# One score matmul for both node terms, statistics of two graphs at once, and two subtractions of maxima on GpSimd

**Profiler page.** How to read it: one execution, slowest core, us unless ns; L and a number is a source line. 1 busy time by engine, 2 the same in 40 slices (tenths; PEclk the granted TensorE clock), 3 DMA queues, 4 the chain that set the end, 5 groups by cost and what they waited for, 6 DMA issues and landing times.

```text
span 742.2 us, 12091 instructions
## 1 busy us (share of the span) xinstructions
PE 672.6 (91%) x4282; PEld 568.8 (77%) x4313; DVE 558.1 (75%) x1591; ACT 497.8 (67%) x1035; POOL 233.0 (31%) x264
## 2 busy tenths in 40 slices
PE   5999999999999999728889999999999999999763
PEld 3777777777777777517789889988899888989752
DVE  5488888888888887752468888888788788887652
ACT  3576767777777676514466778777787877787542
POOL 0122222222222222210443435534445444455410
PEclk9999999999999999956699999999999999999985
DMA  5303030303030301000000000020000200000000
GB/s 124 86 0 86 1 86 0 86 2 86 1 85 1 86 16 41 1 14 15 0 16 15 3 14 16 15 73 15 2 16 15 72 15 1 15 15 16 15 15 28
DMA packets 45580, 22.48 MB, mean 30 GB/s; under 512 B 3152, under 2 KB 45520, under 8 KB 45520
## 3 DMA queue, kind: packets, MB, share of 16 engines
q1 hardware_dynamic: 44304, 21.70, 10.6%
q10 hardware_dynamic: 1216, 0.00, 0.1%
HBM read 17.51 MB, written 4.19 MB: 29 GB/s over the span
## 4 chain that ended last, share of the span: by engine, by line
PE 62%; DVE 15%; ACT 14%; POOL 5%; issue 2%; DMA 0%; SPq 0%; POOLq 0%; ACTq 0%; DVEq 0%
ACT x L557 6%; PE bank_a L835 6%; PE bank_b L835 6%; PE bank_a L837 5%; PE bank_a L836 4%; PE bank_b L837 4%; PE bank_b L836 4%; POOL rstd L466 4%; DVE nmr L739 2%; DVE top L777 2%; PE bank_b L841 2%; ACT score L588 2%; DVE y L792 2%; PE bank_a L841 2%; ACT prob_t L595 2%
## 5 line engine op out<-in xcount | busy, mean ns | idle before, releaser
L447 POOL TENSOR_TENSOR zh<-z_g,h_t 128x512 f32<-128x512 f32 x32 | 41.2, 1289 | 149.8 <-ACT z_g L532 149.8
L777 DVE TENSOR_REDUCE top<-score 128x4 fp32r<-128x512 f32 x96 | 64.8, 675 | 25.5 <-ACT score L588 24.8
L480 POOL TENSOR_TENSOR x<-x_t,x 128x512 f32<-128x512 f32 x16 | 25.0, 1563 | 146.2 <-DVE x_t L786 146.2
L466 POOL TENSOR_TENSOR rstd<-ve,minus_half 128x4 f32<-128x4 f32 x64 | 64.6, 1010 | 5.0
L520 ACT CAST h_hi<-h_t 128x512 fp32r<-128x512 f32 x32 | 19.8, 619 | 50.1 <-DVE h_t L692 50.1
L470 POOL TENSOR_TENSOR prob_t<-x_t,edge_a_c 128x512 f32<-128x512 f32 x48 | 49.3, 1040 | 10.0 <-ACT x_t L562 10.0
L447 POOL TENSOR_TENSOR zh<-z_g,x_t 128x512 f32<-128x512 f32 x16 | 20.6, 1288 | 98.5 <-ACT z_g L532 98.5
L460 POOL TENSOR_TENSOR ve<-mv,eps 128x4 f32<-128x4 f32 x64 | 12.8, 200 | 92.2 <-DVE mv L732 92.2
L588 ACT ACTIVATE score<-bank_a 128x512 f32<-128x512 f32 x40 | 23.7, 592 | 26.0 <-PE bank_a L925 25.9
L695 DVE TENSOR_TENSOR h_lo<-h_t,h_hi 128x512 fp32r<-128x512 f32 x32 | 22.2, 692 | 21.9 <-ACT h_hi L520 21.9
L588 ACT ACTIVATE score<-bank_b 128x512 f32<-128x512 f32 x40 | 23.7, 592 | 20.7 <-PE bank_b L925 20.7
(11 more groups left out here) (234 smaller groups left out, 2275.7 us busy)
## 6 DMA issues: line engine op xcount, KB each, us to landing
x_in<-in_x SPq DMA_DIRECT2D x8, 512.0 KB, 4.2
typ_in<-in_adj SPq DMA_DIRECT2D x8, 512.0 KB, 5.6
y_all<-in_x SPq DMA_DIRECT2D x8, 512.0 KB, 6.6
typ_in<-in_adj SPq DMA_DIRECT2D x16, 256.0 KB, 3.7
out_x<-score SPq DMA_DIRECT2D x16, 256.0 KB, 2.3
w_raw<-in_L_gnn_w_ih SPq DMA_DIRECT2D x1, 192.0 KB, 3.1
w_raw<-in_L_gnn_weight SPq DMA_DIRECT2D x1, 192.0 KB, 3.3
w_raw<-in_L_gnn_w_hh SPq DMA_DIRECT2D x1, 192.0 KB, 3.3
```

The lines of the kernel that those rows point to most:

```text
L447: nc.gpsimd.tensor_tensor(zh[:, X, :], z_g[:, X, :], old[:, X, :], ALU.mult).then_inc(zh_ready[X], 1)
L466: nc.gpsimd.tensor_tensor(rstd[:, Z, n, :], ve[:, Z, n, :], minus_half[:, :], ALU.pow).then_inc(first_rstd if n == 0 else ln_pool[Z], 1)
L777: V.tensor_reduce(top[:, Z, n, :], g4(score[:, Z, n % H, :]), AX.X, ALU.max).then_inc(top_ready[Z], 1)
```

**Old kernel.**

| | before |
|---|---|
| median of 3 runs | 743.96 us (740.7 to 744.63) |
| profiled execution, its own time | 743.92 us |
| its span in the profile | 742.2 us |
| TensorE matmul busy | 672.6 us (91%), 4282 instructions |
| VectorE busy | 558.1 us (75%), 1591 instructions |
| ScalarE busy | 497.8 us (67%), 1035 instructions |
| GpSimd busy | 233.0 us (31%), 264 instructions |
| granted TensorE clock, mean | 0.952 |
| chain that ended last | PE 62%, DVE 15%, ACT 14%, POOL 5%, issue 2% |

**Task.**

```python
def _layernorm(x, axis=-1, eps=1e-05):
    m = jnp.mean(x, axis=axis, keepdims=True)
    v = jnp.var(x, axis=axis, keepdims=True)
    return (x - m) / jnp.sqrt(v + eps)

# layer 1, four heads (layer 3: the same with one head and adj > 0)
f = (jnp.einsum('bni,oi->bno', node_feats, W) + b).reshape(B, N, H, c)
s_src = jnp.einsum('bnhc,hc->bnh', f, a_src)
s_dst = jnp.einsum('bnhc,hc->bnh', f, a_dst)
logits = jax.nn.leaky_relu(s_src[:, :, None, :] + s_dst[:, None, :, :], ALPHA)
logits = jnp.where(adj_matrix[..., None] == 1, logits, NEG_INF)
probs = jax.nn.softmax(logits, axis=2)
out = jnp.einsum('bijh,bjhc->bihc', probs, f)

# layer 2: one of four edge scores, chosen by adj in 1..4
s = jnp.einsum('bid,bjd->bij', hidden * a, hidden)
alpha = jnp.where(adj == 1, leaky_relu(s), NEG_INF)   # and so on for 2, 3, 4
out = jnp.matmul(jax.nn.softmax(alpha, axis=-1), hidden)

x = _layernorm(x + layer(x, adj))                      # four times
```

**Change tried.**

- The score of a head was the mask matmul plus two matmuls, one for the source and one for the destination term. Now one matmul does both: partitions 0 to 63 carry constant rows by head against the expanded destination terms, and partitions 64 to 127 carry the source terms, multiplied by a head mask on VectorE (`s_heads`), against constant rows. The two small copies of the node terms become four, and the row of low parts is made twice.
- `bn_stats` runs over two graphs interleaved, whose even and odd elements give each graph's count, mean and sum of squares; `bn_aggr` is gone, and GpSimd makes variance plus epsilon from the sum.
- For heads 0 and 1 GpSimd subtracts the maxima from the score in SBUF; the matmuls that subtracted them after the transpose are left out.
- The four order lists are new, and stores of results are issued tile by tile, seven behind the loads.

```diff
+ON_POOL = (0, 1)
+LAG = 7
 # POOL_ORDER, ACT_ORDER, DVE_ORDER, PE_ORDER: new orders and ages ("moments" gone, "subtract" added)
...
-            for it in range(1, SETS):
-                for Z in ZS:
-                    sp.wait_ge(masks_ready, sets(it - 1, Z))
-                    load_types(it, Z)
-                for Z in ZS:
-                    store_group(it - 1, Z)
+            for k in range(SETS * NZ + LAG):
+                if k < SETS * NZ:
+                    if k >= NZ:
+                        sp.wait_ge(masks_ready, k - NZ + 1)
+                    load_types(k // NZ, k % NZ)
+                if k >= LAG:
+                    store_group((k - LAG) // NZ, (k - LAG) % NZ)
...
 # GpSimd
-                    nc.gpsimd.tensor_tensor(ve[:, Z, n, :], mv[:, Z, n, :, 1], eps[:, :],
+                    nc.gpsimd.tensor_scalar(ve[:, Z, n, :], stats[:, Z, n, :, 2], 1.0 / D, EPS, ALU.mult,
                                             ALU.add).then_inc(first_added if n == 0 else ln_pool[Z], 1)
...
+                elif name == "subtract":
+                    s = g4(score[:, Z, n % H, :])
+                    pool.wait_ge(top_ready[Z], at(it, U, n + 1))
+                    nc.gpsimd.tensor_tensor(s, s, top[:, Z, n, :].bitcast(F32).unsqueeze(2).to_broadcast([P, G, P]),
+                                            ALU.subtract).then_inc(sub_ready, 1)
...
 # ScalarE
-                    for twice in range(2):
+                    for copy in range(4):
...
-                    nc.scalar.activation(s_rows[0:R, Z, :], b1[0:R, 0:P], ACT.Identity,
+                    nc.scalar.activation(s_rows[:, Z, :], b1[:, 0:P], ACT.Identity,
...
 # VectorE, between the parts
-                V.memset(s_node[:, Z, R:P], 0.0)
-                V.memset(s_rows[R:P, Z, :].bitcast(F32), 0.0)
-                V.memset(s_own[R:P, Z, :].bitcast(F32), 0.0)
-            for h in range(H):
-                V.memset(sel_dst[R:P, h, :].bitcast(F32), 0.0)
-                V.memset(sel_src[R:P, h, :].bitcast(F32), 0.0)
+                V.tensor_copy(s_own[R:P, Z, :], own[R:P, :])
+                V.tensor_copy(s_heads[0:R, Z, :, :], head_rows[0:R, :, :])
...
 # VectorE, steps
-                    for g in range(G):
-                        src = (y2_graph(it, Z, g), x3[:, Z, cols(g)], y[:, Z, cols(g)], y[:, Z, cols(g)])[n]
-                        last = V.bn_stats(stats[:, Z, n, g, :], src)
+                    src = (y2_set(it, Z), x3[:, Z, :], y[:, Z, :], y[:, Z, :])[n]
+                    for pair in range(0, G, 2):
+                        both = g4(src)[:, pair:pair + 2, :].rearrange("p e d -> p d e")
+                        last = V.bn_stats(stats[:, Z, n, pair:pair + 2, :], both)
                     last.then_inc(ln_dve[Z] if n else first_stats, 1)
-                elif name == "moments":
...
-                    V.memset(tick[:, (n + 1) * NZ + Z:(n + 1) * NZ + Z + 1], 0.0)
-                    for g in range(G):
-                        last = V.bn_aggr(mv[:, Z, n, g, :], stats[:, Z, n, g, :])
...
-                    V.scalar_tensor_tensor(out=s_rows[LOW:R, Z, :], in0=b1[LOW:R, 0:P], scalar=c_rows[LOW:R, n:n + 1],
-                                           in1=s_rows[LOW:R, Z, :].bitcast(F32), op0=ALU.add,
-                                           op1=ALU.subtract).then_inc(rows_lo_ready[Z], 1)
+                    for first in (R, 0):
+                        low = slice(first + LOW, first + R)
+                        last = V.scalar_tensor_tensor(out=s_rows[low, Z, :], in0=b1[low, 0:P], scalar=c_rows[low, n:n + 1],
+                                                      in1=s_rows[low, Z, :].bitcast(F32), op0=ALU.add, op1=ALU.subtract)
...
+                    heads = (H, 1)[n]
+                    V.tensor_tensor(s_heads[R:P, Z, 0:heads, :],
+                                    s_rows[R:P, Z, :].bitcast(F32).unsqueeze(1).to_broadcast([R, heads, P]),
+                                    head_rows[R:P, 0:heads, :], ALU.mult)
...
 # TensorE
                     mm(b0, big_ident[:, :], mask[:, Z, m, :], start=True, stop=False)
-                    mm(b0, sel_dst[:, h, :], s_own[:, Z, :], start=False, stop=False)
-                    mm(b0, s_rows[:, Z, :], sel_src[:, h, :], start=False, stop=True).then_inc(u_ready[Z], 1)
+                    mm(b0, s_heads[:, Z, h, :], s_own[:, Z, :], start=False, stop=True).then_inc(u_ready[Z], 1)
...
                 elif name == "transpose_p":
-                    if n == UE:
+                    if n in ON_POOL:
+                        pe.wait_ge(sub_ready, len(ON_POOL) * sets(it, Z) - len(ON_POOL) + ON_POOL.index(n) + 1)
+                    elif n == UE:
...
-                    pe.wait_ge(top_ready[Z], at(it, U, n + 1))
-                    for g in range(G):
-                        last = mm(b1[:, cols(g)], top[:, Z, n, g:g + 1].to_broadcast([P, P]), neg_ident[:, :],
-                                  start=False, stop=(g == G - 1))
+                    if n not in ON_POOL:
+                        pe.wait_ge(top_ready[Z], at(it, U, n + 1))
+                        for g in range(G):
+                            last = mm(b1[:, cols(g)], top[:, Z, n, g:g + 1].to_broadcast([P, P]), neg_ident[:, :],
+                                      start=False, stop=(g == G - 1))
```

More of the change, by code:

```diff
@@ L71 @@
 POOL_ORDER = [
-    (3, "bias", 0), (4, "deviation", 1), (5, "deviation", 2), (4, "scale_x", 1), (4, "scale_x", 2),
-    (6, "deviation", 3), (2, "deviation", 0), (4, "scale_x", 3), (3, "residual", 0),
+    (4, "residual", 0), (4, "deviation", 1), (3, "subtract", 0), (3, "subtract", 1), (5, "deviation", 2),
+    (4, "scale_x", 1), (6, "deviation", 3), (2, "deviation", 0), (4, "scale_x", 2), (2, "bias", 0),
+    (4, "scale_x", 3),
 ]
 ACT_ORDER = [
-    (4, "leaky", 4), (2, "copy_values", 0), (2, "copy_s", 0), (2, "high_rows", 0), (5, "scale", 5),
@@ L77 @@
[L77 to L81, removed]
+    (3, "normalise", 1), (2, "exponential", 0), (2, "scale", 2), (3, "copy_x", 1), (3, "scale_x", 0),
@@ L82 @@
+    (2, "exponential", 1), (4, "normalise", 2), (2, "scale", 3), (3, "copy_edge", 0), (4, "copy_x", 2),
+    (1, "normalise", 0), (2, "exponential", 2), (4, "copy_values", 1), (4, "copy_s", 1), (1, "copy_x", 0),
+    (2, "exponential", 3), (4, "high_rows", 1), (1, "copy_values", 0), (1, "copy_s", 0), (1, "high_rows", 0),
+    (5, "normalise", 3), (3, "leaky", 4), (1, "scale", 0), (4, "scale", 5), (3, "exponential", 4),
+    (1, "scale", 1), (4, "exponential", 5),
 ]
 DVE_ORDER = [
-    (3, "statistics", 1), (2, "maxima", 0), (3, "moments", 1), (4, "inverse", 1), (4, "divide", 1),
@@ L85 @@
[L85 to L89, removed]
+    (6, "inverse", 2), (5, "statistics", 2), (1, "statistics", 0), (6, "divide", 2), (5, "shift", 2),
@@ L90 @@
+    (6, "statistics", 3), (3, "maxima", 2), (2, "shift", 0), (3, "maxima", 3), (2, "masks", 0), (4, "join", 1),
+    (6, "shift", 3), (4, "join", 2), (5, "low_rows", 1), (5, "expand", 1), (4, "join", 3), (2, "low_rows", 0),
+    (2, "expand", 0), (3, "inverse", 0), (3, "divide", 0), (4, "maxima", 4), (5, "maxima", 5),
+    (3, "statistics", 1), (2, "maxima", 0), (2, "maxima", 1), (3, "shift", 1), (4, "inverse", 1),
+    (4, "divide", 1),
 ]
 PE_ORDER = [
-    (3, "edge_scores", 3), (1, "transpose", 0), (4, "transpose_s", 1), (2, "mix_heads", 1), (1, "values", 0),
@@ L93 @@
[L93 to L97, removed]
+    (4, "transpose", 1), (3, "scores", 3), (3, "transpose_p", 1), (4, "edge_scores", 0), (4, "edge_scores", 1),
@@ L98 @@
+    (5, "transpose", 2), (3, "transpose_p", 2), (5, "values", 1), (4, "edge_scores", 2), (2, "transpose", 0),
+    (3, "transpose_p", 3), (5, "transpose_s", 1), (2, "values", 0), (3, "mix_heads", 0), (4, "edge_scores", 3),
+    (2, "transpose_s", 0), (3, "mix_heads", 1), (3, "mix_heads", 2), (3, "mix_heads", 3), (2, "scores", 0),
+    (5, "scores", 5), (2, "scores", 1), (4, "transpose_p", 4), (5, "transpose_p", 5), (4, "mix", 1),
+    (5, "mix", 2), (2, "transpose_p", 0), (2, "scores", 2),
 ]
 OLDEST = 6
+LAG = 7
@@ L159, in program @@
         edge_a_c = sb("edge_a_c", [P, K])
[L160 to L165, removed]
+        sel_1 = sb("sel_1", [P, LOW])
+        sel_2 = sb("sel_2", [P, LOW])
+        sel_sum = sb("sel_sum", [P, S + G])
+        own = sb("own", [P, W])
+        head_rows = sb("head_rows", [P, H, P])
+        c_rows = sb("c_rows", [P, 2])
         b_row = sb("b_row", [P, P])
-        eps = sb("eps", [P, G])
         minus_half = sb("minus_half", [P, G])
@@ L177, in program @@
         of_type = sb("of_type", [P, NZ, K - 1, W], I16)
-        stats = sb("stats", [P, NZ, 4, G, 6])
-        mv = sb("mv", [P, NZ, 4, G, 2])
+        stats = sb("stats", [P, NZ, 4, G, 3])
         ve = sb("ve", [P, NZ, 4, G])
@@ L195, in program @@
             one_wide = sb_0("one_wide", [P, S])
-            a_rows = sb_0("a_rows", [P, R])
+            a_rows = sb_0("a_rows", [P, P])
             b_and_0 = sb_0("b_and_0", [P, 2])
@@ L203, in sb_1 @@
```

(83 more changed lines are left out.)

**Outcome.** Run time went up by 2.6%.

The changed kernel took 761.64 us (median; 760.45 to 762.3) against 742.33 us of the kernel before in the same comparison: a ratio of 1.0256, 95% interval 1.0218 to 1.0295. It is slower by about 19 us, where 27 us less had been forecast.

A forecast was written before the change was run, and what follows sets the result against it. TensorE's instruction stream was taken to bound the second part: 22.8 us a beat less 2.0 us gives 20.8, with added waits 21.1; a 1.7 us gain over 16 tiles is 27 us, so 717 us, range 705 to 737 us.

The forecast's parts named there:

- The beat is set by TensorE's instruction stream: Second part, one tile per beat: TensorE, busy 96% of the stretch, was taken to set the 22.8 us beat.
- a few tenths more of waiting per beat: Second part: TensorE would wait a few tenths of a us more, mostly for ScalarE at 88%, giving 21.1 us.
- forecast 20.8 of TensorE's own work: Second part: the 22.8 us beat less 2.0 us of removed matmuls, before any added waiting.
- TensorE loses 2.0 us a beat: Second part: 1.2 us from five score matmuls, 0.8 us from maximum-subtracting matmuls at two of six transposes.
- The price of one score matmul: Score steps: each of five removed 128x512 matmuls advances TensorE by 0.24 us, 1.2 us a beat.
- VectorE goes to about 17.5 us a beat: Second part: from 18.7 us, less 2.4 us of aggregations, plus two multiplies and two small row operations.
- The 2.4 us for the aggregations: VectorE in the second part: 16 aggregations of 153 ns each leave every beat.
- The wide statistics: VectorE's layer norms: without a measured row, assumed no slower in sum than the narrow statistics.
- GpSimd takes two subtractions near 1.27 us: Second part: GpSimd's work per beat rises from 10.8 to 13.3 us and still fits.
- ScalarE goes to 18.3 us: Second part: four copies of 189 ns raise ScalarE from 17.6 us a beat, to 88%.
- The way to the other side: Second part: TensorE standing 2.5 us for both subtractions loses 0.5 us net, 752 us; slower by over 0.5% had 0.07.
- Filling, draining and the switch stay as they are: Outside the steady beats: times stay about equal, since new starting copies replace clears of similar size.

**Why the prediction was wrong.**

**The main cause.** In part 2 one tile passes per beat. The beat is set by a ring of waits: each step waits for a step on another engine, until the chain is back where it began, one tile later. The new order lists made this ring longer. The kernel before with these lists and the new order of stores, and none of the new operations, took 764.8 us, the changed kernel 761.6 us, the kernel before about 742 us; their beats were 24.5, 24.0 and 22.8 us. In the first two, GpSimd makes the reciprocal root of a tile's last layer norm first and that of a younger tile's first layer norm behind it, and VectorE stands 2.08 us for the second. The kernel before makes the roots in the same order, but VectorE has other steps to do meanwhile: between 500 and 600 us it idled 1.1 us ahead of its shifts, and in the changed kernel 8.3 us. Exchanging the two in GpSimd's list, nothing else, brought the changed kernel to 747.9 us, 13.7 of the 19.3 us. The lists and the order of stores were not tried apart.

**The beat is set by TensorE's instruction stream: the step that failed.** It was read from TensorE's busy share of 96%, and it did not hold even for the kernel before. The chain of waits there also comes back every 22.78 us through VectorE, GpSimd and ScalarE, and only 6.5 us of it are TensorE's. Of the matmuls that the change takes out, two of 0.23 and 0.24 us stood in that chain, about 0.5 of the 2.0 us; the others ran beside it. TensorE stood still for only 0.8 us a beat there, so the two were close, but a cut on TensorE alone could not shorten the rest of the ring. In the changed kernel TensorE was busy 90% and had 5.1 of the 24.0 us of the chain. The prediction allowed a few tenths more of waiting per beat, mostly for ScalarE; it was 3.2 us (24.0 against the forecast 20.8 of TensorE's own work). The diff rewrote four lists, and their order was not followed through even once, though the steps of the ring stand in them.

**TensorE loses 2.0 us a beat.** The price of one score matmul, 0.24 us from the chain and not its busy mean of 0.39 us, was right: the new kernel's score step advances by 0.39 and 0.23 us, without the third piece. But TensorE's busy time fell only from 22.0 to 21.6 us a beat, so a saving of 2.0 us on the engine is not shown; what took up the rest is open. The change also lengthened the ring. With the exchange made, the chain of one beat holds 0.69 us for the rows by head and 0.35 us for the second row of low parts, which are new. It also holds two blocked shifts of 0.94 and 0.72 us, where the chain of the kernel before had 1.00 and 0.34. That is 1.04 + 0.32 = 1.4 us more on the path, against the 0.5 us that left it. This sum is an estimate from one beat of each chain; other pieces of the two chains differ as well, since the beats are 22.7 and 22.8 us, and no run took each term away by itself. With free shifts and the exchange the time was 752.7 us, and not lower.

**VectorE goes to about 17.5 us a beat.** It was busy 85.5% of 24.04 us, 20.6 us. The 2.4 us for the aggregations were too large: their durations overlap, and a group of four filled 0.37 us (501.45 to 501.82), 1.5 us a beat. The shift was not in the sum at all: its mean went from 446 to 848 ns, four in a beat, 1.6 us. The two products and two row operations took 0.69, 0.29 and twice 0.35 us, 1.7 us in all; with them even 18.7 less 2.4 comes to 18.0 and not 17.5. The wide statistics were no slower than the narrow ones, as assumed (a group fills 0.76 us where it filled 0.86). And a sum of busy time was the wrong question. The new product and the second row operation stand between the row of scores and the score matmul, so they cost latency. With the old lists and no subtraction on GpSimd, the new score matmul and statistics took 783.8 us: TensorE waited 2.75 us a beat for that path, and then ran at a granted clock of 0.66 over 5 us. So the new operations are not harmless; in the old lists they cost more than the new lists do.

**GpSimd takes two subtractions near 1.27 us, ScalarE goes to 18.3 us.** A subtraction took 1.04 us, GpSimd was busy 12.8 us and ScalarE 17.9 us a beat. Both fitted, as forecast; the subtraction had been priced a fifth too high.

**The way to the other side was TensorE standing for both subtractions, 752 us.** The sign came out but not the mechanism: in the changed kernel TensorE's loads waited only 1.0 us in 200 us for the subtractions. With the old lists and the subtractions placed by hand that wait did appear, and the kernel took 812.9 us; how much of the 29 us beyond the same kernel without subtractions is the hand-made place is open.

**Filling, draining and the switch stay as they are.** The first tile's first normalisation began 5.4 us earlier (319.3 and 324.7 us), the 15 beats to the last one's took 17.6 us longer, and the drain behind it was 4.3 us longer (81.6 and 77.3 us): 16.5 us, the difference of the two spans. Here the step held in sum: the two ends together were 1.1 us shorter. In the beats from 613 us on the granted clock was 0.92 to 0.94, and they grew to 24.5 to 24.8 us.

**What to carry to other kernels.**

In a software pipeline whose engines follow fixed lists, a cut in the fullest engine pays only if no ring of waits is as long as the new beat. Follow the chain of the kernel before through one whole beat first, and see which of the pieces that are to go stand in it; an engine that is busy 96% need not be what sets the beat. Write down, for the new lists, which step of each engine stands behind which, and add the lengths around; a younger tile's step behind an older one's on a small engine is the first thing to try the other way around. Work moved off the full engine has to be priced by where it stands on a tile's path, and a freed step may only land beside the next operation that blocks it.

**What the runs showed of the hardware.**

- A VectorE operation of 128x4 elements with two SBUF tensors as inputs took 0.15 us alone and up to 1.00 us beside a GpSimd operation on 128x512 elements, and ended within 0.04 us of its end. Four operations with one SBUF tensor each filled 0.57 us together in the same places. The Trainium skill, page "SBUF — State Buffer", section "Who interferes with whom", says that a VectorE instruction with two SBUF inputs contends with a GpSimd one that reads SBUF, and that contention is an exclusive lock on a shared port pair. By that rule a shift that comes second ends when GpSimd's operation does or after it; the trace agrees, four times in a beat.
- A mask made by VectorE from int32 in SBUF, with a single input, was held as well: 1.50 us instead of 0.41 beside a GpSimd operation of 1.31 us.
- TensorE's clock fell to its lower level inside a beat: with the old lists and no subtractions, behind a stop of 2.75 us, the granted clock was 0.66 over 5 us, and four transposes advanced by 0.85 us instead of 0.44. With the shift made by four small operations it was 0.50 over 2 us behind a stop of 0.41 us; the beats with a dip took 24.0 to 24.2 us and those without one 23.0 us. Why it dips in some beats and not in others of the same kernel, no run here tells.
